# One-hot planes in runs of four edges, and a new order of the work behind the graph selection

### Which function is being tuned?

```python
x = x + conv(ln_c(x))                 # x: 4 x 128 x 32 x 32; per image: relu(xn^T xn)^2 weights on W x + b
t = tokens(x)                         # 4096 tokens x 128
t = t + ffn(ln_t(t))

def ffn(x):                           # x: 4096 x 128; 524288 random edges over 32768 nodes
    h = (x @ W_gat)                   # 4 heads x 4 experts; indices at or above the last token read the last row
    e = leaky_relu(a_src[src] + a_dst[dst], 0.2)
    alpha = segment_softmax(e, dst)
    agg = segment_sum(h[src] * alpha, dst) + b_gat
    scores = layernorm(agg).mean_over_heads()      # 4 scores of each token
    g = softmax over the top 2 of 4 scores
    return sum_e g[e] * (gelu(x @ W1[e] + b1[e]) @ W2[e] + b2[e])
```

### Which lines change?

RUN goes from 2 to 4, so that a plane's flags lie in runs of four. EARLY goes from one chunk to two: chunks 0 and 1 are scaled by ScalarE between experts. ScalarE's order changes: `outputs(3)` and two experts of chunk 4 come ahead of the wait for the flag, `weights(2)`, `finish_exp(1)` and others move, and `scale(2)` and `scale(3)` go ahead of `weights_last(0)`. On VectorE the last conv add and the features go ahead of `fill_slots`, the first eight planes no longer fill the gap before `inverse2(7)`, the ranks are split off `gates`, `gates(0)` goes ahead of `logits(2)`, and `logits_last(1)` ahead of `gates(1)`.

```diff
--- before.py
+++ after.py
@@ -75,7 +75,7 @@
 HB = 64
 HC = 2
 OP = OC // HC
-RUN = 2
+RUN = 4
 assert OP * HC == OC and OP % RUN == 0
 
 LAST_G = GROUPS - 1
@@ -83,7 +83,7 @@
 PARTS_OF = [(0, 2 * GT), (2 * GT, 3 * GT), (3 * GT, T)]
 
 
-EARLY = range(1)
+EARLY = range(2)
 LATE = range(3 * GT // (CH // P), J)
 
 
@@ -1007,6 +1007,8 @@
             hidden(3, 3, EXPERTS)
             hidden(4, 0, 1)
 
+            outputs(3)
+            hidden(4, 1, 3)
             act.wait_ge(s_flag, 1)
             full = act.value_load(flag[0:1, 0:1], min_val=0, max_val=1)
             with act.If(full):
@@ -1014,37 +1016,43 @@
                     act.wait_ge(s_dl, i + 1)
                     A(d_z, d_z, ACT.Exp).then_inc(s_de, 1)
             finish_exp(0)
-            outputs(3)
-            hidden(4, 1, EXPERTS)
+            hidden(4, 3, EXPERTS)
             hidden(5, 0, 1)
             outputs(4)
             finish_gate(0)
-            hidden(5, 1, 3)
-            weights(2)
+            hidden(5, 1, 2)
+            scale_early(0, 0)
+            hidden(5, 2, 3)
+            scale_early(0, 1)
             hidden(5, 3, EXPERTS)
+            scale_early(0, 2)
             hidden(6, 0, 1)
             outputs(5)
+            weights(2)
+            hidden(6, 1, 2)
+            scale_early(0, 3)
+            hidden(6, 2, 3)
+            scale_early(1, 0)
+            hidden(6, 3, EXPERTS)
             finish_exp(1)
-            hidden(6, 1, 2)
-            scale_early(0, 0)
-            hidden(6, 2, 3)
-            scale_early(0, 1)
-            hidden(6, 3, EXPERTS)
-            scale_early(0, 2)
             hidden(7, 0, 1)
             outputs(6)
+            scale_early(1, 1)
+            hidden(7, 1, 2)
             finish_gate(1)
-            hidden(7, 1, 3)
             weights_last(1)
+            hidden(7, 2, 3)
+            scale_early(1, 2)
             hidden(7, 3, EXPERTS)
-            scale_early(0, 3)
+            scale_early(1, 3)
             outputs(7)
+            scale(2)
+            scale(3)
             weights_last(0)
             finish_exp(2)
-            for j in range(1, 5):
-                scale(j)
+            scale(4)
+            scale(5)
             finish_gate(2)
-            scale(5)
             for j in LATE:
                 scale(j)
 
@@ -1371,15 +1379,14 @@
             for g in range(1, GROUPS):
                 take_group(g)
             inverse2(6)
+            add_conv_last()
+            features(0, J - 1)
             fill_slots()
-            slot_fields()
-            add_conv_last()
-            group_flags()
-            features(0, J - 1)
-            step(V.tensor_reduce(lnb_h[:, :], lnb[:, :].rearrange("p (h e) -> p e h", e=EXPERTS), AX.X, ALU.add))
-            one_hots_lo(0, 0, 8)
             inverse2(7)
             features(J - 1, J)
+            slot_fields()
+            group_flags()
+            step(V.tensor_reduce(lnb_h[:, :], lnb[:, :].rearrange("p (h e) -> p e h", e=EXPERTS), AX.X, ALU.add))
             dve.wait_ge(s_F, 2)
             step(head_sum(AD, adst, slice(0, T)))
 
@@ -1644,11 +1651,10 @@
                 chain(V.tensor_reduce(s3, v_sc, AX.X, ALU.max))
                 V.tensor_tensor(v_gate, v_sc, per_token(s3, EXPERTS), ALU.subtract).then_inc(s_fl, 1)
 
-            def gates(i):
+            def ranks(i):
 
                 ts, n = part_of(i)
-                v_agg, v_agg2, v_sc, v_rank, v_gate = (a[:, ts, :] for a in (agg, agg2, sc, rank, gate))
-                s0, s2 = st[0][:, ts], st[2][:, ts]
+                v_agg, v_agg2, v_sc, v_rank = (a[:, ts, :] for a in (agg, agg2, sc, rank))
                 s_own = v_sc.unsqueeze(3).to_broadcast([P, n, EXPERTS, EXPERTS])
                 s_oth = v_sc.unsqueeze(2).to_broadcast([P, n, EXPERTS, EXPERTS])
                 a4, b4 = he(v_agg), he(v_agg2)
@@ -1658,6 +1664,12 @@
                 chain(V.tensor_tensor(b4, b4, above[:, :, :].unsqueeze(1).to_broadcast([P, n, EXPERTS, EXPERTS]), ALU.mult))
                 chain(V.tensor_tensor(a4, a4, b4, ALU.add))
                 chain(V.tensor_reduce(v_rank, a4, AX.X, ALU.add))
+
+            def gates(i):
+
+                ts, n = part_of(i)
+                v_rank, v_gate = (a[:, ts, :] for a in (rank, gate))
+                s0, s2 = st[0][:, ts], st[2][:, ts]
                 dve.wait_ge(s_fe, 2 * i + 2)
                 chain(V.scalar_tensor_tensor(v_gate, v_rank, 1.5, v_gate, ALU.is_lt, ALU.mult))
                 chain(V.tensor_reduce(s0, v_gate, AX.X, ALU.add))
@@ -1672,7 +1684,7 @@
                 dve.wait_ge(s_d1, DENSE_KEY_STEPS + 3 + 3 * (i + 1))
 
 
-            one_hots_lo(0, 8, HB)
+            one_hots_lo(0)
             def dense_maxima(i):
 
                 ts = slice(*PARTS_OF[i])
@@ -1738,16 +1750,18 @@
 
             shares(0)
             scores(0)
+            ranks(0)
+            gates(0)
             logits(2)
-            gates(0)
             sums(2)
             dve.wait_ge(s_d, done[0])
             with dve.If(full):
                 dense_results(1)
             shares(1)
             scores(1)
+            ranks(1)
+            logits_last(1)
             gates(1)
-            logits_last(1)
             sums_last(1)
             dve.wait_ge(s_d, done[0])
             logits_last(0)
@@ -1759,6 +1773,7 @@
             with dve.If(full):
                 dense_sums(2)
             scores(2)
+            ranks(2)
             gates(2)
             for j in range(2):
                 store(j)
```

### Where does the old version spend its time?

One profiled execution on the slowest core, in us unless ns is written; L12 is line 12 of the kernel. 1 busy time (PEld: TensorE's weight loads), 2 busy tenths in 40 slices (PEclk: granted clock), 3 DMA queues, 4 the chain that ended last, 5 costly groups with the idle time before them and its releaser, 6 DMA issues.

```text
span 403.4 us, 6687 instructions
## 1 busy us (share of the span) xinstructions
PE 349.4 (87%) x2034; PEld 234.4 (58%) x2034; DVE 333.7 (83%) x1377; ACT 222.5 (55%) x437; POOL 221.0 (55%) x251
## 2 busy tenths in 40 slices
PE   4989899999999999589399679969949897986696
PEld 2744456565656445246395575649637474666696
DVE  0599999999987999969919999998955588459987
ACT  4568577877686767233005423442262768695950
POOL 3214173737343302107777778778877777789520
PEclk9899999999999999869879979997968999999699
DMA  6940000000280000030111011100122011100014
GB/s 216 414 119 2 0 2 1 2 2 0 46 122 2 2 0 2 1 33 9 8 10 8 10 8 8 8 9 9 8 10 11 7 7 8 9 6 0 1 54 157
DMA packets 14521, 13.36 MB, mean 33 GB/s; under 512 B 8715, under 2 KB 12563, under 8 KB 14102
## 3 DMA queue, kind: packets, MB, share of 16 engines
q1 hardware_dynamic: 10390, 11.64, 10.4%
q0 software_dynamic: 4096, 1.32, 5.6%
HBM read 10.42 MB, written 2.52 MB: 32 GB/s over the span
## 4 chain that ended last, share of the span: by engine, by line
DVE 46%; PE 18%; POOL 17%; issue 7%; ACT 6%; DMA 4%; DVEq 0%; SPq 0%; POOLq 0%
POOL G L592 17%; DVE work L1137 6%; DVE work L1133 6%; PE bank L824 6%; DVE work L1075 6%; DVE work L1071 5%; PE bank L699 5%; PE bank L711 4%; DVE prod L1458 3%; DVE half_k L1071 2%; DVE work L1193 2%; DVE numb L1461 2%; DVE prod L1445 2%; PE bank L642 1%; DMA work<-cold_d 1%
## 5 line engine op out<-in xcount | busy, mean ns | idle before, releaser
L592 POOL DMA_INDIRECT G<-feat_d,slot_s x128 | 138.1, 1079 | 51.7 <-issue 38.7
L946 ACT ACTIVATE hid<-bank,b_sb 128x512 f32<-128x512 f32 x64 | 43.0, 689 | 75.2 <-PE bank L699 75.1
L699 PE MATMUL bank<-xc,w_sb 128*128 128x512 f32 (+1 forms) x128 | 64.5, 633 | 6.1 <-ACT hid L946 6.1
L755 PE MATMUL bank<-work 128*128 128x512 f32 x128 | 66.4, 601 | 3.3 <-POOL work L533 1.6
L711 PEld LDWEIGHTS bank<-w_sb,hid 128*128 128x128 f32 x512 | 62.1, 196 | 10.4 <-issue 9.2
L711 PE MATMUL bank<-w_sb,hid 128*128 128x128 f32 x512 | 64.0, 282 | 0.1
L910 ACT ACTIVATE work<-bank 128x512 f32<-128x512 f32 x64 | 38.3, 600 | 19.0 <-PE bank L747 18.2
L721 PE MATMUL bank<-work 128*128 128x128 bf16 x396 | 29.0, 245 | 17.1 <-DVE work L1300 17.1
L1294 DVE TENSOR_SCALAR work<-lo_b 128x264 bf16<-128x264 bf16 x192 | 33.3, 350 | 9.0 <-PE bank L721 8.3
L699 PEld LDWEIGHTS bank<-xc,w_sb 128*128 128x128 f32 x128 | 22.9, 203 | 30.6 <-ACT hid L946 17.2
L915 ACT ACTIVATE work<-work 128x512 f32<-128x512 f32 x64 | 40.1, 628 | 0.0
(11 more groups left out here) (226 smaller groups left out, 604.2 us busy)
## 6 DMA issues: line engine op xcount, KB each, us to landing
work<-in_L_ffn_edge_index SPq DMA_DIRECT2D x2, 2048.0 KB, 14.1
x_sb<-in_x SPq DMA_DIRECT2D x4, 512.0 KB, 14.9
G<-feat_d,slot_s POOLq DMA_INDIRECT x128, 2.9
out<-x_sb SPq DMA_DIRECT2D x8, 256.0 KB, 2.1
work<-cold_d SPq DMA_DIRECT2D x8, 192.0 KB, 4.8
w_sb<-in_L_ffn_W SPq DMA_DIRECT2D x1, 512.0 KB
w_sb<-in_L_ffn_W SPq DMA_DIRECT2D x2, 256.0 KB
feat_d<-F SPq DMA_DIRECT2D x1, 280.0 KB, 7.1
```

The costliest lines, as they stand in the source:

```text
L592: pool.indirect_dma_start(out=G[:, g * S + i, :], out_offset=None, in_=feat_d[:, :], in_offset=bass.IndirectOffsetOnAxis(ap=slot_s[:, g, i ...
L699: mm(bank[f][:, :], w1_sb[:, e, f * P:(f + 1) * P], xc[:, bass.ds(j * CH, CH)], start=True, stop=True).then_inc(s_hid, 1)
L755: mm(bank[B_OUT + k2 % 2][:, :], tT[:, b * MT + m2, :], sim2[:, (i - LAG) % 4, :], start=(m2 == 0), stop=(m2 == MT - 1)).then_inc(s_out, 1)
L946: A(hid[:, e % 2, f, :], bank[f][:, :], ACT.Gelu, bias=b1_sb[:, e, f:f + 1]).then_inc(s_gelu, 1)
```

### How fast was the old version?

| | |
|---|---|
| time, median of 3 | 403.84 us (403.71 to 406.12) |
| profiled execution, time / span | 405.4 us / 403.4 us |
| granted TensorE clock, mean share of full | 0.937 |
| busy: TensorE / VectorE / ScalarE / GpSimd | 87% / 83% / 55% / 55% |
| gathers, L592, 128 | 138.1 us busy, 1079 ns each |
| planes, L1294 and L1300, 192 each | 33.3 and 32.8 us busy |
| histogram products, L721, 396 | 29.0 us busy, 17.1 us idle before them |
| chain that ended last, by engine | VectorE 46%, TensorE 18%, GpSimd 17%, issue 7%, ScalarE 6%, DMA 4% |

### What did the forecast say?

A relay from last conv add and features through GpSimd's gathers to the tail, also needing ScalarE, was taken to bound the kernel; last half's start 355.5 + scales 3 + remainder 33.1 = 391.6, say 392 us, range 387 to 398.

### Faster or slower?

Slower: a run takes 2.0% more time than it did.

The kernel became slower: 413.65 us median (411.73 to 415.22) against 404.98 us for the kernel before, a ratio of 1.0196 with a 95% interval of 1.0112 to 1.0281. The forecast was 392 us, range 387 to 398.

A forecast was written before the change was run, and what follows sets the result against it.

The forecast's parts named there:

- the sum: End of the kernel: 355.5 + 3 + 33.1 = 391.6 us, say 392; about 396 if planes stay at 176 ns.
- the second half of the last gathered group: Near the kernel's end: held only by the last gathers plus landing, starting at about 355.5 us instead of 370.30.
- the plane gain: VectorE's plane writes: 25 to 30 ns less than 176 ns each, about 10 us over 384 planes.
- The rival: TensorE's one-hot reads: doubled step doubles three counts of 132 matmuls, 10 us each, ending about 409 us; slower 0.05.
- Gathers: GpSimd after the last conv add and features: every gather about 4.5 us earlier; gathers disturbed by planes 1 us shorter.
- the scales of two chunks: ScalarE behind the start of the last half group: scaling two chunks first, priced at 3 us.
- The expert loop: Expert loop, with earlier planes and no flag wait on ScalarE: ends some 12 us earlier, freeing ScalarE for the tail.
- The stall of 5.37 us: PE ahead of the fourth chunk's outputs: removed because ScalarE no longer waits there for the flag.
- VectorE's wait of 6.99 us at the gates: VectorE, first half of the last group: no longer waits behind the gates, 6.99 us idle before.

### Why was the prediction wrong?

**Main cause.** The forecast was 392 us (387 to 398), and the kernel took 413.65. The forecast took it that TensorE's histogram products stay as they were, 10 us for a round of 132. That step failed. With the planes in runs of four, neighbouring values that a product reads lie 8 bytes apart instead of 4, and a round took 15.8 us instead of 9.1 to 10.0: on average 120 ns a product instead of 73, 18.4 us of TensorE's time over three rounds. With the new order kept and the runs set back to two, a round took 9.2 to 10.3 us and the kernel 400.5 us instead of 413.65. With runs of four alone in the old order it took 413.2 us, against 405.25 for the kernel before. So the runs of four cost 13 us in the new order, and turn a gain of 1.4% (the new order alone, ratio 0.9864) into a loss of 2%.

**Where the sum missed.** The forecast let the second half of the last gathered group start at 355.5 us and the profiled execution end 36.1 us later, at 391.6. In the kernel after that half started at 368.6 and the end came 41.4 us later, at 410.0. With the runs set back to two, the half started at 357.6 and the end came 41.3 us later. So of the 18 us that the end came too late, the runs of four cost 11 ahead of that half, the new order without the plane gain came 2 us late to it, and 5 were lost behind it, whatever the runs (see ScalarE, below). The sum is also one of the span, and was given as the time: the execution that it was worked out from had a span of 403.4 us and a time of 405.4.

**Which reader.** It is the moving operand. With the weights in runs of four and the moving operand in runs of two, a round took 9.5 to 10.2 us and the kernel 397.3 us; with the two exchanged, 15.6 us and 413.6 us (one run each). The Trainium skill, "SBUF — State Buffer", section "Specifications (TRN2)", says that SBUF, the on-chip memory in which the planes lie, has 16-byte lines, that at least two hits in a line are needed for full bandwidth, and that each cross to a new line pays a penalty. By its first part a step of 8 bytes, with two hits in a line, would read as fast as one of 4, and these runs disagree for the moving operand: 120 ns against 73. Its second part agrees in direction, as a step of 8 bytes crosses into a new line twice as often.

**The rival was named and held too unlikely.** The forecast gave slower 5%, with the doubled step as its mechanism and 409 us as its time. The mechanism was right. That 409 came near 413.65 was in part luck. It let the three rounds double, 30 us more, and its time lies 17 us above the forecast, so that 13 us were taken to vanish in waits. With the order kept and the runs raised from two to four, the rounds grew by 18.6 us in all, and 13 of them reached the time, although the planes got cheaper. TensorE's waits for planes, 17.1 us before and 7.6 after, can't absorb longer products freely, since the planes have one buffer: each round must end before VectorE may write the next. In the kernel after VectorE waited 14.15 us there (8.26 before) and 9.77 us for the closing of the histogram, where it had not waited before, so the flag, the gates and the last experts all moved back.

**Planes.** 25 to 30 ns less for a plane were forecast, an estimate with no row behind it; it was 20 (176 to 157). The Trainium skill, "Vector Engine (DVE) Microarchitecture Reference", section 5.2, says that a port streams at the full rate only while its elements come in runs of at least two adjacent 4-byte words, starting on an 8-byte boundary. The trace agrees in direction: four bf16 flags are as long as such a run, and the planes got cheaper. The gain could not pay: 384 planes saved about 7 us of VectorE, while the 396 products cost 18.4 us more of TensorE.

**Gathers.** The first gather was to come 4.5 us earlier and came 4.2 us earlier. The last one was to come 5.5 us earlier and came 10.7 us earlier, because a gather beside planes in runs of four took 0.945 us instead of 1.115 (medians between 185 and 197 us). This gain was worth nothing here: the gathered rows were ready some 17 us before VectorE got to the last half group at 368.6 (last issue at 347.5, 0.94 us long, 2.8 us to landing). The step that this half would be held only by the gathers, from 355.5 on, failed through the late rounds: in the new order with runs of two VectorE got to it at 357.6, about when the last rows landed (issue at 354.4, 2.8 us to landing).

**ScalarE at the end.** The change puts the scales of two chunks ahead of the last exponentials, and they were priced at 3 us. That term was too small. The two scales took 4.79 us, and behind them came a table load of 1.28 us that the kernel before had done ahead of its wait. With the new order and runs of two VectorE waited 7.11 us for these exponentials, where the kernel before did not wait. With the exponentials put ahead of the two scales the wait was 2.42 us, and the kernel fell from a ratio of 0.9864 to 0.975, some 4.6 us, to 393.5 us. Without the plane gain the sum was 396 us of the span; the new order with runs of two had a span of 398.9, and of the 5.2 us that its end came too late behind the last half, 4.1 are this wait beyond the 3 us in the sum.

**The expert loop.** It was to end some 12 us earlier. The stall of 5.37 us that TensorE had ahead of the fourth chunk's outputs is gone, as forecast, and so is VectorE's wait of 6.99 us at the gates. But with runs of four the loop ended at 373.3 us, 7 us later than the 366.2 of before, since the slower rounds run ahead of it on the same engine. With runs of two in the new order it ended at 361.2, only 5 us earlier than before: there TensorE waited 5.25 us for ScalarE near its end, and ScalarE had itself waited 4.26 us for the logits of the last group's first half, which the new order asks for in the middle of the last chunk. The new order turned one wait into another; this was read in the trace and not tried.

### What carries over to other kernels?

A layout between two engines has a writer and a reader, and the cheaper side must be weighed against the other in time per round, on the engine that the round waits for. Here the writer gained 20 ns a plane and the reader lost 46 ns a product. Giving each operand the run that its own reader bears kept the gain where it was free: 397.3 us, in one run, against 400.5 with runs of two for both. And an order that frees an engine early loses part of its worth (here 1.1% of 2.5%) if the next engine's program puts work that can wait ahead of what the end waits for. The two mends together were not tried.

### What did the runs show of the hardware that was not expected?

- TensorE streamed a moving operand of 128 bf16 columns at 73 ns a product with a step of 4 bytes and at 120 ns with a step of 8 bytes (means of 396), at the same or a higher granted clock; the step of the weights did not change the pace of a round. With 8 bytes a round took as long in a stretch at a granted clock of 0.84 as in one at 1.00 (15.79 and 15.76 us).
- Gathers on GpSimd ran slower beside VectorE's plane writes in runs of two than in runs of four, with the same operation and the same number of elements. All gathers that start between 185 and 197 us, in the kernel before and then in the kernel after (duration ns, min/median/max):

```profile
L592 POOL DMA_INDIRECT G<-feat_d,slot_s x9: 1074/1115/1126, 185.2 to 196.5; - x9
```

```profile
L592 POOL DMA_INDIRECT G<-feat_d,slot_s x10: 940/945/947, 184.8 to 196.1; - x10
```

  In runs of four they are as fast as the last gathers of the kernel before, far from any plane (0.94 us). The run length does it and not the order: in the same window the median was 1.106 us in the new order with runs of two, and 0.946 us in the old order with runs of four. Over 128 gathers that was 6.6 us of GpSimd's time (138.1 to 131.5). What in the plane writes holds the gathers up was not tried.
